# Two fused transformer layers: low-rank factors loaded first, one filling group fewer, a full bias product, new orders

### Which function is being tuned?

```python
x = x + L0_attn(layernorm(x))   # 16 query heads, 4 key/value heads of 64, rope; q, k, v and output
                                # projections each x @ W.T + x @ A.T @ B.T * 2, with rank 8
x = x + L0_ffn(layernorm(x))    # 8 experts, 128 -> 512 -> 128, gelu, the best 2 weighted, bias b2 by expert
x = x + L1_attn(layernorm(x))   # 16 heads of 8, biases
x = x + L1_ffn(layernorm(x))    # 32 gated experts of 64, the best 4 of 4 groups, one shared expert
```

### Which lines change?

The low-rank factors 0 and 1 are issued on ScalarE's queue ahead of the identity; on SyncE's queue the first weights wait until the first factor tile is cleared, and the second weights go behind the third factors. One of five filling groups at the start is left out. The product of expert weights and `b2` has 128 rows in place of 32: its left side moves to the tile `cwT1`, cleared by VectorE at the start, and only its first 32 rows are copied. All four order strings are new; of them the first lines are shown.

```diff
@@ -53,7 +53,7 @@
 NR = len(ROPED)
 NFAST, NFASTW = 3, 0
 ROPED_BANK = [7, 6, 5]
-WARM, WARM_FOLD, WARM_TURN = 5, 1, 1
+WARM, WARM_FOLD, WARM_TURN = 4, 1, 1
 
 RANKS_OF = ((1, 0, 128), (0, 128, 512), (2, 512, 768), (1, 768, 896), (0, 896, 1536))
 WPIECES = ((0, 256), (256, 256), (512, 512), (1024, 512))
@@ -81,52 +81,52 @@
...
 TENSOR_ORDER = (
-    "foldw xT0 foldw*2 roped*2 foldw roped*2 foldo*2 values roped scores roped scores foldo*2 roped scores xT0 "
...
+    "foldw xT0 foldw*2 roped*3 foldw roped foldo*2 values roped scores foldo roped scores foldo roped scores xT0 "
...
 SCALAR_ORDER = (
-    "highw ropek highw*2 high*2 highw high values foldo exps*2 scale exps*2 scale exps scale*2 exps foldo scale "
...
+    "highw*2 ropek highw high*2 highw values foldo high exps*2 scale*2 exps*2 scale exps scale foldo exps scale*2 "
...
 VECTOR_ORDER = (
-    "side0*4 rows1 sumw side0 sumw side0 sumw spin*2 sumw sum spin sum spin low side1 low side1 sum spin side1 "
...
+    "side0*4 sumw side0*2 sumw*2 spin*3 sumw sum*2 spin low side1 low side1 sum spin side1 low max*2 spin inv max "
...
 POOL_ORDER = (
-    "root0 loww*3 sum high loww root1 low load0 sum high low sum*2 high*2 scale low*2 foldo sum high sum low "
-    "foldo scale sum high low high sum low high sum high sum low low1 low scale high sum low1 high low low1 sum "
...
+    "root0 loww*3 sum high loww root1 low load0 sum high low sum*2 high*2 scale low*2 foldo sum*2 high low sum "
+    "high scale high low low1 foldo sum high low sum high low1 sum low scale low high low sum*2 scale high*2 low1 "
...
@@ -243,8 +243,8 @@
         top8, topi, topf = sb("top8", [P, 2, T, 8]), sb("topi", [P, 2, T, 8], U32), sb("topf", [P, 2, T, 8])
         cw0 = sb("cw0", [P, NS, T, PAD1])
         cw1 = sb("cw1", [P, T, P])
-        cwT0 = probs[0:PAD1, 15 * S:16 * S]
         cwT1 = sb("cwT1", [P, S])
+        cwT0 = cwT1
 
 
         qkv1 = v_area[:, 0:T * 3 * D].rearrange("p (t c) -> p t c", t=T)
@@ -480,10 +480,11 @@
 
                     sp.dma_start(lora_w[n][0:RANK, :], a["lora_w"][n, :, 0:LORA_WIDTH[n]]).then_inc(lora_loaded[n], 16)
 
+                sp.wait_ge(lora_zeroed, 1)
                 load_weights(0)
-                load_weights(1)
                 sp.wait_ge(lora_zeroed, 3)
                 load_lora(2)
+                load_weights(1)
                 load_weights(2)
                 sp.dma_start(rope[:, 0, :], a["rope"]).then_inc(rope_loaded, 16)
                 load_weights(3)
@@ -748,7 +749,7 @@
 
                         pe.wait_ge(added0, 2)
                     for t in range(T):
-                        mm = pe.matmul(bank[6][:, t * D:(t + 1) * D], cwT0[:, t * P:(t + 1) * P], b2_0[0:PAD1, :],
+                        mm = pe.matmul(bank[6][:, t * D:(t + 1) * D], cwT0[:, t * P:(t + 1) * P], b2_0[:, :],
                                        start=True, stop=True)
                     mm.then_inc(biases0_psum, 1)
 
@@ -1021,9 +1022,9 @@
                     act.wait_ge(lora_zeroed, n + 1)
                     act.dma_start(lora_w[n][0:RANK, :], a["lora_w"][n, :, 0:LORA_WIDTH[n]]).then_inc(lora_loaded[n], 16)
 
-                act.dma_start(ident[:], a["ident"]).then_inc(ident_loaded, 16)
                 load_lora(0)
                 load_lora(1)
+                act.dma_start(ident[:], a["ident"]).then_inc(ident_loaded, 16)
 
                 def high_weights(n):
 
@@ -1355,6 +1356,7 @@
                     dve.memset(lora_w[n], 0.0).then_inc(lora_zeroed, 1)
                 own = Chain(dve, dve_own)
                 link, step, after = own.link, own.step, own.after
+                step(dve.memset(cwT0[:, :], 0.0))
 
                 def norm(s, src):
 
@@ -1579,7 +1581,7 @@
 
                 def copy_cwT0(s):
                     dve.wait_ge(cwT0_psum, s + 1)
-                    dve.tensor_copy(cwT0[:, :], bank[7 - s][0:PAD1, 0:S]).then_inc(cwT0_ready, 1)
+                    dve.tensor_copy(cwT0[0:PAD1, :], bank[7 - s][0:PAD1, 0:S]).then_inc(cwT0_ready, 1)
                     yield
 
                 def norm_third(s):
```

More of the change, by code:

```diff
@@ L83 @@
 TENSOR_ORDER = (
-    "foldw xT0 foldw*2 roped*2 foldw roped*2 foldo*2 values roped scores roped scores foldo*2 roped scores xT0 "
-    "turnp roped scores turnp roped turnp*2 roped scores turnp roped outs turnp roped scores turnp values turnp "
-    "scores roped scores turnp roped turnp outs turnp*2 roped scores turnp roped scores turnp roped turnp outs "
-    "turnp roped scores*2 turnp*2 roped turnp outs turnp roped turnp*2 scores*2 project0*2 scores turnp*2 outs "
[10 rows of a table removed]
-SCALAR_ORDER = (
-    "highw ropek highw*2 high*2 highw high values foldo exps*2 scale exps*2 scale exps scale*2 exps foldo scale "
-    "exps scale exps*2 scale exps scale exps values exps scale pair scale exps scale*3 exps*2 pair exps scale*3 "
-    "exps*3 scale exps scale pair scale exps scale exps*2 scale*2 exps pair exps scale*2 exps scale*2 exps*2 "
-    "scale pair exps scale exps*2 scale pair exps scale langs0 scale pair scale experts0 up0 pair up0*7 langs0 "
[3 rows of a table removed]
@@ L108 @@
-VECTOR_ORDER = (
-    "side0*4 rows1 sumw side0 sumw side0 sumw spin*2 sumw sum spin sum spin low side1 low side1 sum spin side1 "
[L110 to L114, removed]
[8 rows of a table removed]
@@ L124 @@
-POOL_ORDER = (
-    "root0 loww*3 sum high loww root1 low load0 sum high low sum*2 high*2 scale low*2 foldo sum high sum low "
-    "foldo scale sum high low high sum low high sum high sum low low1 low scale high sum low1 high low low1 sum "
-    "scale high sum low*2 high sum low1*3 high low*2 low1 sum scale sum low1 high low load1 low1 sum scale high "
-    "low1*2 low low1*2 high low root0 scale low1*2 scale low1 clear1 root1 pads1 padv1 pads1 low1 root0 rows1*2 "
-    "clear1 padv1 root1 rows1*2 root0 root1")
+    "foldw xT0 foldw*2 roped*3 foldw roped foldo*2 values roped scores foldo roped scores foldo roped scores xT0 "
@@ new lines @@
+    "turnp*2 roped scores roped turnp*2 roped scores turnp roped turnp outs scores turnp roped scores turnp "
+    "values turnp*2 roped scores turnp roped outs turnp roped scores*2 turnp roped turnp*2 roped outs turnp*2 "
+    "roped scores*2 turnp roped turnp*2 outs turnp*2 roped scores*2 project0*2 scores turnp*2 outs turnp*2 scores "
[10 rows of a table added]
+SCALAR_ORDER = (
+    "highw*2 ropek highw high*2 highw values foldo high exps*2 scale*2 exps*2 scale exps scale foldo exps scale*2 "
+    "exps*2 scale exps*2 scale*2 exps scale values exps scale exps pair scale exps scale exps*2 scale*2 exps "
+    "scale pair exps scale exps scale pair exps scale*2 exps*2 scale*2 exps*2 pair exps*2 scale*4 exps*2 scale*2 "
[4 rows of a table added]
@@ new lines @@
+VECTOR_ORDER = (
+    "side0*4 sumw side0*2 sumw*2 spin*3 sumw sum*2 spin low side1 low side1 sum spin side1 low max*2 spin inv max "
+    "side1 inv spin max side1*2 inv probT max spin inv probT max spin probT inv*2 max spin probT max*2 inv spin "
+    "probT inv max probT inv max inv probT spin max inv probT max probT inv spin max*3 probT inv spin probT rows1 "
+    "probT inv spin inv*2 max*2 probT spin inv probT max inv probT spin inv max probT*2 spin inv max*2 probT max "
+    "inv spin inv probT*2 max inv probT*2 spin inv max*3 inv max inv side0*4 max side0 inv probT*2 inv probT*2 "
[9 rows of a table added]
@@ new lines @@
+POOL_ORDER = (
+    "root0 loww*3 sum high loww root1 low load0 sum high low sum*2 high*2 scale low*2 foldo sum*2 high low sum "
+    "high scale high low low1 foldo sum high low sum high low1 sum low scale low high low sum*2 scale high*2 low1 "
+    "low sum high low low1*2 low sum scale low1 sum high sum high*2 low1 low*2 low1*3 low sum scale high low1*2 "
+    "root0 load1 low low1 scale pads1 low1*2 scale low1 pads1 root1 clear1 padv1 low1 root0 rows1 padv1 rows1 "
+    "clear1 root1 rows1*2 root0 root1")
```

### Where does the old version spend its time?

How to read it: one execution, slowest core, us unless ns; L and a number is a source line. 1 busy time by engine, 2 the same in 40 slices (tenths; PEclk the granted TensorE clock), 3 DMA queues, 4 the chain that set the end, 5 groups by cost and what they waited for, 6 DMA issues and landing times.

```text
span 228.7 us, 5497 instructions; the slowest of 8 cores (227.5 to 228.7 us)
## 1 busy us (share of the span) xinstructions
PE 220.2 (96%) x1878; PEld 194.8 (85%) x1878; DVE 176.1 (77%) x532; ACT 146.8 (64%) x380; POOL 78.2 (34%) x130
## 2 busy tenths in 40 slices
PE   8989999999999999999999999899999899999995
PEld 6877878778886789999999999876777689998995
DVE  4799998899879956567558185893798998998592
ACT  2548989999889872499535624669757835635320
POOL 5669999999985404100010202101110000000000
PEclk9999999999999999999999999999999999999999
DMA  4999970003591099518400110601000007700960
GB/s 108 264 114 325 337 245 1 0 3 95 159 304 59 12 274 154 125 19 232 146 0 0 49 46 3 185 0 26 23 0 4 3 7 186 183 0 34 217 148 23
DMA packets 7368, 23.53 MB, mean 103 GB/s; under 512 B 1781, under 2 KB 3470, under 8 KB 6574
## 3 DMA queue, kind: packets, MB, share of 16 engines
q1 hardware_dynamic: 6046, 14.90, 25.6%
q0 software_dynamic: 1120, 8.19, 12.9%
q10 hardware_dynamic: 176, 0.09, 0.2%
HBM read 22.07 MB, written 0.33 MB: 98 GB/s over the span
## 4 chain that ended last, share of the span: by engine, by line
PE 73%; DVE 19%; DMA 3%; issue 3%; POOL 0%; ACT 0%; SPq 0%; DVEq 0%; POOLq 0%
PE bank L730 12%; PE bank L547 10%; PE bank L542 7%; PE bank L674 7%; PE bank L544 6%; PE bank L543 6%; PE bank L638 5%; PE bank L928 4%; PE bank L686 3%; PE bank L795 3%; PE bank L559 3%; DMA wqkv<-cw_rows 2%; PE bank L827 2%; PE bank L841 2%; DVE xn L1372 2%
## 5 line engine op out<-in xcount | busy, mean ns | idle before, releaser
L1110 ACT ACTIVATE h_area<-bank,b 128x256 f32<-128x256 f32 x64 | 25.6, 476 | 26.4 <-PE bank L730 19.9
L730 PE MATMUL bank<-w,h_area 128*128 128x128 f32 x256 | 32.4, 275 | 0.0
L1069 ACT ACTIVATE probs<-bank,nmax 128x256 f32<-128x256 f32 x64 | 29.8, 484 | 3.4 <-DVE nmax L1449 2.8
L730 PEld LDWEIGHTS bank<-w,h_area 128*128 128x128 f32 x256 | 30.7, 192 | 0.0
L1155 ACT ACTIVATE k_area<-bank,b 128x256 f32<-128x256 f32 x34 | 15.9, 477 | 19.9 <-PE bank L544 18.8
L1207 POOL TENSOR_TENSOR rstd<-var,minus_half 128x2 f32<-128x2 f32 x8 | 5.6, 703 | 65.6 <-DVE var L1367 65.6
L542 PE MATMUL bank<-xT_l,w_h 128*128 128x256 f32 x88 | 26.2, 298 | 0.3 <-DVE w L1744 0.3
L1076 ACT ACTIVATE probs<-probs,rsums 128x256 f32<-128x256 f32 x56 | 25.2, 519 | 0.9 <-DVE rsums L1460 0.9
L544 PE MATMUL bank<-xT_h,w_h 128*128 128x256 f32 x88 | 24.8, 282 | 0.0
L1127 ACT ACTIVATE probs<-bank 128x512 f32<-128x512 f32 x32 | 18.3, 601 | 5.9 <-PE bank L827 5.7
L1449 DVE TENSOR_REDUCE nmax<-bank 128x2 f32<-128x512 f32 x32 | 21.5, 679 | 0.5 <-PE bank L638 0.2
(11 more groups left out here) (224 smaller groups left out, 576.4 us busy)
## 6 DMA issues: line engine op xcount, KB each, us to landing
w_h<-in_w POOLq DMA_DIRECT2D x1, 2176.0 KB, 11.0
stage<-in_w SPq DMA_DIRECT2D x4, 544.0 KB, 5.0
stage<-in_w SPq DMA_DIRECT2D x4, 512.0 KB, 6.9
w<-in_w SPq DMA_DIRECT2D x1, 2048.0 KB, 19.9
w_0h<-in_w POOLq DMA_DIRECT2D x1, 2048.0 KB, 13.8
w_0l<-cw_rows SPq DMA_DIRECT2D x8, 256.0 KB, 6.1
wqkv<-in_zeros POOLq DMA_DIRECT2D x1, 1536.0 KB, 12.2
wqkv<-cw_rows SPq DMA_DIRECT2D x6, 256.0 KB, 6.3
```

The costliest lines, as they stand in the source:

```text
L730: mm = pe.matmul(bank[4 + ee % 2][:, t * D:(t + 1) * D], hT[:, (ee % 2) * 4 + c, t * P:(t + 1) * P], w2_0[:, 4 * (ee % E0) + c, :], start= ...
L1069: act.activation(prob[:, i % 4, t, :], s_bank(i)[:, t * S:(t + 1) * S], ACT.Exp, bias=nmax[:, i % 4, t:t + 1], accum_out=psums[:, i % 4, t ...
L1110: act.activation(hT[:, c % 8, :], bank[n % 2][:, c % 2 * S:(c % 2 + 1) * S], ACT.Gelu, bias=b1_0[:, c % C0:c % C0 + 1]).then_inc(hid0_read ...
```

### How long did it take before?

| | value |
|---|---|
| time of the profiled execution | 230.51 us |
| span of its slowest core | 228.7 us (cores 227.5 to 228.7) |
| TensorE (PE) busy | 220.2 us, 96% of the span |
| VectorE (DVE) busy | 176.1 us, 77% |
| ScalarE (ACT) busy | 146.8 us, 64% |
| GpSimd (POOL) busy | 78.2 us, 34% |
| granted TensorE clock | 1.000 on each core |
| chain that ended last | PE 73%, DVE 19%, DMA 3%, issue 3% |

### What was predicted before the run?

TensorE, busy 220.2 of 228.7 us, was taken as the bound, with VectorE bounding 12.38 to 30 us. 230.61 - 0.3 (start) - 0.2 (new orders) = 230.1 us, range 229.1 to 231.2.

### Faster or slower?

Run time went up by 1.8%.

With the change the kernel takes 235.37 us (median of 4 runs, 234.16 to 250.36), beside 230.71 us before (4 runs, 230.34 to 231.21). The ratio is 1.0179, 95% interval 1.0143 to 1.0216: slower by about 4.1 us.

A forecast was written before the change was run, and what follows sets the result against it.

The forecast's parts named there:

- the strongest way to that side: Later identity and second weights, or a new order in the VectorE-bound stretch, delay the softmax chain by a microsecond: 231.5 us.
- The start, 0.3 to 0.45 us gained by a shorter filling: Kernel start: one filling group fewer frees at most about 0.33 us, earlier first weight sum 0.1 us; 0.3 us kept.
- 0.1 was forecast: At the start, the first weight sum moves from 6.19 to about 6.1 us; GpSimd's end follows by 0.1 us.
- TensorE's own queue: At the start it ends at 8.90 us; two of ten filling records fewer take away 0.90 us, not all gained.
- the forecast 0.3 us: Gain kept for the start, since VectorE bounds 12.38 to 30 us and passes on only its own queue's earlier start.
- The identity lands 1.5 us later, still ahead of the normalized x: At the start, the identity's load lands some 1.5 us later than now, still before normalized x is ready.
- The extra clearing is free: At the start, the extra clearing falls in VectorE's wait for x and costs nothing.
- The bias product of 128 rows costs 0: Its four matmuls, off any wait, keep their 128 columns when filled to 128 rows: 0 us.
- The new orders, -0.2 us from 8.5 us of idle time: Later stages: new orders change which waits meet, given -0.2 us, with an uncertainty larger than the gain itself.

The follow-up runs named there:

- the attempt to take the pause away: The changed kernel with zeros and first expert low half put back, and GpSimd scaling before it issues the 2.2 MB expert load: 231.34 us, ratio 1.0015 to the kernel before.

### Why was the prediction wrong?

The prediction was 230.1 us, range 229.1 to 231.2, with 0.23 for slower and 231.5 us as the strongest way to that side. It is 235.4 us, beside 230.7 us before.

- **Main cause.** The new GpSimd order issues two clearing transfers (2 MB of zeros) behind a norm at which GpSimd stands for 10 us, so at 92 us and not at 78. They then stand in front of a 544 KB weight load issued at 95 us: its first packet moves 3.8 to 6.1 us after its issue (before, 0.9 to 1.2 us), and it lands after 9.0 to 12.7 us (before, 3.6 to 4.4 us). VectorE waits up to 4.75 us for it, with the additions of expert outputs behind, and TensorE stands for 2.1 to 2.5 us on five of eight cores. Moving that one piece back brought the ratio to the kernel before from 1.0179 down to 1.0052, which is 2.9 of the 4.1 us; moving it alone in the kernel before made that one slower by 1.0063. On the three cores where TensorE hardly waits, the first zeros land 6.5 to 7.5 us after their issue, on the five others after 9.0 to 11.6 us; why they differ the runs don't show.
- **The start, 0.3 to 0.45 us gained by a shorter filling: right in kind, too large.** The normalized x did start 0.44 us earlier and the first weight sum 0.23 us (0.1 was forecast), but the first q/k product only 0.06 us and the first scores 0.17 us. Over the six traces with the new start and the two with the old one the q/k product starts at 8.60 and 8.75 us on average, so about 0.15 us is gained. The mis-sized term is TensorE's own queue, which was to end 0.90 us earlier with two filling records of 0.45 us each gone. The records behind them then ran at the same half pace (six of them took 1.70 us on core 2, and 0.88 before), so that the queue still ended last. When the pace doubles differs from core to core and from trace to trace with the same start, so a part of the 0.06 us is chance. On four cores, where it was two before, TensorE waits for the factors' transfer as well (0.42 us on core 1). The loads, the filling and the bias product with the old orders gave 0.9989 (0.9968 to 1.0011), which holds both 0 and the forecast 0.3 us.
- **The identity lands 1.5 us later, still ahead of the normalized x: in part.** It lands 2.0 us later on average, and on five of eight cores behind the end of that normalization, by 0.3 to 0.6 us; the transposition, held up by TensorE's queue, still found it there. In two other kernels with the same loads one core each waited 0.4 and 0.7 us for it.
- **The extra clearing is free: not contradicted.** It doesn't show in the time of the change with old orders.
- **The bias product of 128 rows costs 0: right.** Eight records, median 270 ns each before and 275 ns after.
- **The new orders, -0.2 us from 8.5 us of idle time: this is the step that failed.** Idle time bounds what an order can win. It says nothing of what it can lose: with the old orders the rest of the change measured 0.9989, so the 4.1 us of loss come with the new ones. The loss had a place that could be read beforehand: in GpSimd's order the clearing (`clear1`) goes from ahead of the second sequence's norm (`root1`) to behind it, and in the trace of before GpSimd idles 9.52 us at that norm. The prediction looked for losses in the softmax chain (231.5 us), not at transfers that an order moves.
- **What was left out.** A pause of 1.8 us near 69 us on every core: VectorE's normalization takes 2.40 us there beside a busy GpSimd, 0.60 us beside an idle one. And what a pause brings: a granted clock of 0.50 for a while on some cores. The time is that of the slowest core, so it is enough that one of eight is hit. Of the 1.0052 left with the zeros put back, an expert low half that waits for its weights ahead of the fold makes up to 0.3% (two ratios whose intervals overlap), and with it put back 1.0022 (0.9997 to 1.0046) is left. That the clock drops make this rest is read from the runs of that kernel: the four without a drop on any core took 230.54 us on average, the seven with one 232.05 us, the kernel before 230.97 us (spans of cores with a drop 229.95 us, of the others 228.19 us). It is not shown by a kernel without the pause; the attempt to take the pause away only gave it another cause.

### What carries over to other kernels?

When an order changes, first follow each piece that issues a transfer: what does its engine wait for just ahead of it, when will it leave now, and which transfer with a waiting reader does it meet there. A large transfer that nobody needs soon belongs ahead of a wait, not behind it. On many cores the time is that of the worst one, so look at the spread of the cores before the mean of anything, and keep a wait with a varying length out of the way of work that the bottleneck needs.

### What was not expected of the hardware?

- A 544 KB load took 12.2 us from issue to landing behind 2 MB of zeros issued 2 to 3 us earlier; without them it takes 3.7 us. The Trainium skill (DMA: Bandwidth & Descriptors, "Issuing engines are not separate DMA queues") says that transfers from different engines' queues interleave on the same 16 DMA engines. The trace agrees as to the same engines, and on interleaving only in part: here one came from GpSimd's queue and the other from SyncE's, and from 95 to 101 us only GpSimd's packets moved (95.5% of the 16 engines), from then on both.
- Two `tensor_scalar` of 128x128 took 0.60 us with GpSimd idle and 2.40 us with it at work, and putting GpSimd's work elsewhere gave back 0.60 us.
- At the start TensorE's records come at half pace until a time that lay anywhere from 4.1 to 7.0 us on the cores of two traces. With two of ten filling records gone the first q/k product starts about 0.15 us earlier, where the two took 0.90 us.
- A TensorE pause of 1.8 us was followed on some cores, not all, by a clock of 0.50: 12 of 72 core spans had a drop with the zeros put back, none of 352 in the kernel before, which has no such pause.
